# A graph attention layer and a relational layer: queries kept as three 16-bit parts, joined steps, an earlier start of the projections, and fewer loads and releases in the last stage

## The edit

Each projected query is stored as three bfloat16 parts that add up to it (the second and third are made by VectorE in the projection stage), and the selecting one-hot matrix is bfloat16, so that one float32 product becomes three 16-bit products into the same accumulator. Products of queries and keys overwrite the keys in their slot; two steps share one reduction and one weighting; the lag of the weighing grows by one step. A new block's first sum multiplies the old accumulator by zero (`keep`), so accumulators and queries share memory. The one-hot row of a chunk's first node moves from VectorE to ScalarE, and the second MLP layer uses half as many, twice as wide, products. The first rows of x and the weights are loaded, and the first seven blocks normalised, while the edge tables are made; some tables are finished during the projections. In the last stage indices come eight groups at a time, slots are released in pairs, and TensorE computes the slot number once a step.

```diff
-        edge_tables(nc, t, src, dst, edge_type, edge_weight, dstrow_d, pens_d, line_d, src_d, rel_d, norm_d, past_d)
+        p = projection_tiles(nc)
+        edge_tables(nc, t, p, x, wq, wk, wv, src, dst, edge_type, edge_weight, dstrow_d, src_d, rel_d, norm_d, past_d)
         with ExitStack() as att_ctx:
-            att = att_ctx.enter_context(nc.sbuf_tensor("att", [P, BLOCKS, H, HD1], F32, side="right"))
-            with nc.sbuf_tensor("q", [P, BLOCKS, D], F32) as q:
-                node_projections(nc, t, q, att, x, wq, wk, wv, kv_d)
-                attend(nc, t, q, att, edge_attr, w1, b1, w2, b2, kv_d, mlp_d, dstrow_d, pens_d, line_d, src_d)
+            shelf = att_ctx.enter_context(nc.sbuf_tensor("shelf", [P, BLOCKS + 1, 3 * D], BF16, side="right"))
+            q = shelf[:, 1:BLOCKS + 1, :]
+            att = shelf[:, 0:BLOCKS, :].bitcast(F32)[:, :, 0:H * HD1]
+            node_projections(nc, t, p, q, att, x, kv_d, pens_d, line_d)
+            attend(nc, t, q, att, edge_attr, w1, b1, w2, b2, kv_d, mlp_d, dstrow_d, pens_d, line_d, src_d)
...
+            load_edges(0, dst, dst_i, dst_in)
+            load_batch(sp, p, x, 0)
+            load_edges(1, src, src_i, src_in)
+            load_edges(2, edge_type, typ_i, typ_in)
+            load_edges(3, flat_w, nrm_f, nrm_in)
+            for i, m in enumerate((wq, wk, wv)):
+                sp.dma_start(p["w"][:, :, i * D:(i + 1) * D], m.rearrange("(c p) n -> p c n", p=P)).then_inc(p["w_in"], 16)
...
+            dve.wait_ge(p["x_in"], 16 * X_LOADS)
+            for j in range(B):
+                nc.vector.bn_stats(p["stats"][:, j, :], p["xin"][:, j, :]).then_inc(p["stats_ready"], 1)
+            dve.wait_ge(p["stats_ready"], B)
+            for j in range(B):
+                nc.vector.bn_aggr(p["mv"][:, j, :], p["stats"][:, j, :]).then_inc(p["mv_ready"], 1)
...
+            def q_part(part, n):
+                return q[:, bass.ds(n, 1), part * D:(part + 1) * D].rearrange("p a d -> p (a d)")
+            def split(i, j):
+                n = B * i + j
+                first = isinstance(i, int) and i == 0
+                dve.wait_ge(q0_ready, n + 1)
+                nc.vector.scalar_tensor_tensor(out=qr[:, j, :], in0=qq[SLOT[j]][:, 0:D], scalar=HD ** -0.5, in1=q_part(0, n),
+                                               op0=ALU.mult, op1=ALU.subtract).then_inc(qr_ready, 1)
+                if not (first and j < 1):
+                    second(n - 1, (j - 1) % B)
+                if not (first and j < 2):
+                    third(n - 2, (j - 2) % B)
+            def second(n, j):
+                dve.wait_ge(qr_ready, n + 1)
+                nc.vector.tensor_copy(q_part(1, n), qr[:, j, :]).then_inc(q1_ready, 1)
+            def third(n, j):
+                dve.wait_ge(q1_ready, n + 1)
+                nc.vector.tensor_tensor(q_part(2, n), qr[:, j, :], q_part(1, n), ALU.subtract)
...
-            loaded(0)
-            for m in range(B):
-                moments(0, m)
-            aggregate(0, range(B))
-            invert(0)
-            for m in range(B):
-                normalise(0, m)
...
 SLOTS = 2 * R
-LATE = R + 3
+LATE = R + 4
 PICKS = 4
+DOTS = 2
+WEIGHS = 2
 HOTS2 = 2
 PASSES = STEPS // SLOTS

...
-        far_node = sb("far_node", [P, 2 * P])
-        pickT = sb("pickT", [P, PICKS, 2 * P])
+        far_node = sb("far_node", [P, 2 * P], BF16)
+        pickT = sb("pickT", [P, PICKS, 2 * P], BF16)
...
-        prod = sb("prod", [P, 2, D])
...
+            def first_of(c):
+                if not first(c):
+                    act.wait_ge(first_ready, c)
+                nc.scalar.activation(far_first[:, :], t["iota"][0:1, :], ACT.Abs, scale=-1.0,
+                                     bias=t["dst"][0:1, bass.ds(2 * R * c, 1)]).then_inc(far1_ready, 1)
+                act.wait_ge(far1_ready, c + 1)
+                if not first(c):
+                    act.wait_ge(line_down, c)
+                nc.scalar.activation(first_node[:, :], far_first[:, :], ACT.Relu, scale=-1.0,
+                                     bias=t["one"][0:1, 0:1]).then_inc(first_ready, 1)
...
-                for k in range(2):
-                    for g in range(U):
-                        last = nc.tensor.matmul(p_mlp[g * Q32:(g + 1) * Q32, k * P:(k + 1) * P], w2s[:, half, :],
-                                                hid[:, k, g, :], start=(half == 0 and k == 0), stop=(half == 1),
-                                                skip_group_check=True)
+                for g in range(U):
+                    last = nc.tensor.matmul(p_mlp[g * Q32:(g + 1) * Q32, 0:2 * P], w2s[:, half, :],
+                                            hid[:, :, g, :], start=(half == 0), stop=(half == 1), skip_group_check=True)
...
                 for k in range(2):
-                    last = nc.tensor.matmul(p_q[u % 2][:, k * D:(k + 1) * D], pickT[:, u % PICKS, k * P:(k + 1) * P],
-                                            q[:, bass.ds(b, 1), :], start=True, stop=True)
+                    for part in range(3):
+                        last = nc.tensor.matmul(p_q[u % 2][:, k * D:(k + 1) * D], pickT[:, u % PICKS, k * P:(k + 1) * P],
+                                                q[:, bass.ds(b, 1), part * D:(part + 1) * D].rearrange("p b d -> p (b d)"),
+                                                start=(part == 0), stop=(part == 2))
                 last.then_inc(q_done, 1)
...
-            def add_up(s, u):
+            def add_up(s, u, batch):
                 pe.wait_ge(hot_ready, s + 1)
-                pe.wait_ge(weighed, s + 1)
+                pe.wait_ge(weighed, batch + 1)
...
-                if not first(s):
-                    dve.wait_ge(dots_done, s)
-                nc.vector.tensor_tensor(prod[:, :, :], p_q[u % 2][:, :].rearrange("p (k d) -> p k d", k=2), rows[:, u, :, 0:D],
+                keys = rows[:, u, :, 0:D]
+                nc.vector.tensor_tensor(keys, p_q[u % 2][:, :].rearrange("p (k d) -> p k d", k=2), keys,
                                         ALU.mult).then_inc(prod_done, 1)
-                dve.wait_ge(prod_done, s + 1)
-                if u % R == 0 and not (isinstance(s, int) and s < 2 * R):
-                    dve.wait_ge(score_done, n * 2 + u // R - 1)
-                nc.vector.tensor_reduce(dots[:, x, :, u % R, :], prod[:, :, :].rearrange("p k (h c) -> p k h c", h=H),
-                                        AX.X, ALU.add).then_inc(dots_done, 1)
+                if (u + 1) % DOTS == 0:
+                    a, r = u + 1 - DOTS, (u + 1 - DOTS) % R
+                    dve.wait_ge(prod_done, s + 1)
+                    if r == 0 and not (isinstance(s, int) and s < 2 * R):
+                        dve.wait_ge(score_done, n * 2 + u // R - 1)
+                    nc.vector.tensor_reduce(dots[:, x, :, r:r + DOTS, :].rearrange("p k r h -> p r k h"),
+                                            rows[:, a:u + 1, :, 0:D].rearrange("p s k (h c) -> p s k h c", h=H),
+                                            AX.X, ALU.add).then_inc(dots_done, 1)
...
-                nc.vector.tensor_scalar(first_node[:, :], t["iota"][0:1, :], t["dst"][0:1, bass.ds(2 * s0, 1)], None,
-                                        ALU.is_equal).then_inc(link, 1)
...
             def weigh(s, u, c, x):
-                if u % R == 0:
+                r = u % R
+                if r == 0:
                     dve.wait_ge(wgt_ready, c + 1)
-                v = rows[:, u, :, D:KV].rearrange("p k (h c) -> p k h c", h=H)
-                nc.vector.tensor_tensor(v, v, wgt[:, x, :, u % R, :].unsqueeze(3).to_broadcast([P, 2, H, HD1]), ALU.mult).then_inc(weighed, 1)
+                v = rows[:, u:u + WEIGHS, :, D:KV].rearrange("p s k (h c) -> p (s k) h c", h=H)
+                w = wgt[:, x, r:r + WEIGHS, :, :].rearrange("p r k h -> p (r k) h").unsqueeze(3).to_broadcast([P, 2 * WEIGHS, H, HD1])
+                nc.vector.tensor_tensor(v, v, w, ALU.mult).then_inc(weighed, 1)
...
-                to = acc[:, bass.ds(b, 1), :]
-                nc.vector.tensor_tensor(to, to, sums[u % 2][:, 0:KV - D].unsqueeze(1), ALU.add).then_inc(added, 1)
+                to = att[:, bass.ds(b, 1), :].rearrange("p b e -> p (b e)")
+                nc.vector.scalar_tensor_tensor(out=to, in0=to, scalar=t["keep"][:, bass.ds(s, 1)], in1=sums[u % 2][:, 0:KV - D],
+                                               op0=ALU.mult, op1=ALU.add).then_inc(added, 1)
...
-                    if is_step(s - LATE):
+                    if is_step(s - LATE) and (u - LATE) % WEIGHS == 0:
                         v = u - LATE
                         weigh(s - LATE, v % SLOTS, 2 * i + v // R, (v // R) % 2)
...
     ctx, sb, ps, sem = phase(nc)
     with ctx:
         onehot = sb("m_oh", [P, HOTS, 2, P])
-        idx = sb("m_idx", [P, PAIRS_IN_RING, 4], I32)
+        idx = sb("m_idx", [P, 2, 2 * HALF], I32)
...
-        idx_in = sem("m_idx_in", PAIRS_IN_RING)
+        idx_in = sem("m_idx_in", 2)
...
             def body(i):
```

(118 more changed lines are left out.)

228 lines of the change are left out of this document (123 added, 105 removed).

## The program it belongs to

```python
h = relu(layernorm(x))
Q, K, V = h @ Wq, h @ Wk, h @ Wv                     # 8 heads of 32
score = (Q[dst] * K[src]).sum(-1) / sqrt(32) + relu(efeat @ W1 + b1) @ W2 + b2
alpha = segment_softmax(score, dst)
x = x + segment_sum(alpha * V[src], dst) @ Wo + bo
h = relu(layernorm(x))
msg = (h @ weight[rel])[src] * norm * sigmoid(h @ gate_weight[rel])[src]
out = x + relu(segment_sum(msg, dst))
```

## Baseline

| what | value |
|---|---|
| median of 3 runs | 6577.47 us (6575.93 to 6584.35) |
| profiled execution | 6580.9 us, span 6579.0 us |
| granted TensorE clock, mean | 0.861 |
| TensorE / VectorE / ScalarE / GpSimd busy | 4883.7 / 3438.0 / 3315.2 / 3294.1 us |
| moved by DMA | 929.54 MB, mean 141 GB/s |

### One profiled run, no edit

The page is one execution under the profiler, slowest core; times in us unless marked ns, Lnnn a source line. Parts: engine busy times, 40 slices in busy tenths (PEclk is TensorE's granted clock), DMA queues, the critical chain, the costliest instruction groups (busy, mean ns, idle before and its releaser), DMA issues. The chain is left out here.

```text
span 6579.0 us, 116413 instructions
## 1 busy us (share of the span) xinstructions
PE 4883.7 (74%) x22948; PEld 3005.9 (46%) x22949; DVE 3438.0 (52%) x7946; ACT 3315.2 (50%) x8031; POOL 3294.1 (50%) x3311
## 2 busy tenths in 40 slices
PE   5798888889989889898889999444444455455555
PEld 3455555555555555555544444223333333333333
DVE  3277787777777777787843333222222222222224
ACT  2377777777777777777644444222222222222222
POOL 0155555555555555555610000566666666666665
PEclk8899999999999999999899999666666667666767
DMA  3466676666666666667644444333332333333333
GB/s 94 143 177 190 194 192 184 190 184 190 189 190 188 191 191 188 186 189 193 187 138 140 141 141 141 100 86 85 85 85 84 86 86 86 84 85 87 86 84 112
DMA packets 624257, 929.54 MB, mean 141 GB/s; under 512 B 158510, under 2 KB 460736, under 8 KB 624193
## 3 DMA queue, kind: packets, MB, share of 16 engines
q0 software_dynamic: 208384, 648.75, 35.0%
q1 hardware_dynamic: 415808, 280.06, 14.7%
HBM read 795.60 MB, written 132.88 MB: 141 GB/s over the span
## 5 line engine op out<-in xcount | busy, mean ns | idle before, releaser
L919 POOL DMA_INDIRECT kv_rows<-kv_d,idx x1664 | 1739.7, 1045 | 1314.1 <-PE sums L1096 831.6
L1678 PE MATMUL m_sums<-m_rows,m_oh 128*128 x3328 | 1197.7, 519 | 1236.7 <-issue 979.4
L1616 POOL DMA_INDIRECT m_rows<-msg_d,m_idx x1568 | 1502.8, 958 | 939.0 <-issue 430.8
L1660 ACT ACTIVATE m_rows<-m_rows,m_norm 128x256 f32<-128x256 f32 x1568 | 710.8, 500 | 1714.5 <-DMA m_rows<-msg_d,m_idx 1577.2
L1678 PEld LDWEIGHTS m_sums<-m_rows,m_oh 128*128 128x128 f32 x3328 | 819.4, 262 | 1615.3 <-issue 1480.9
L1701 DVE TENSOR_TENSOR agg<-agg,m_sums 128x256 f32 x832 | 350.3, 421 | 1752.4 <-DMA kv_rows<-kv_d,idx 872.1
L1096 PE MATMUL sums<-kv_rows,onehot 128*128 128x264 f32 x3328 | 960.3, 412 | 187.4 <-ACT onehot L976 167.3
L1057 PE MATMUL p_q<-q,pickT 128*128 x3328 | 910.3, 397 | 30.5 <-DVE prod L1146 11.6
L1096 PEld LDWEIGHTS sums<-kv_rows,onehot 128*128 128x128 f32 x3328 | 577.4, 193 | 610.0 <-issue 329.2
L939 ACT ACTIVATE hid<-p_hid,b1s 128x512 f32<-128x512 f32 x784 | 495.4, 683 | 461.5 <-PE p_hid L1035 385.3
L1057 PEld LDWEIGHTS p_q<-q,pickT 128*128 128x128 f32 x3328 | 629.0, 195 | 216.6 <-issue 129.0
(11 more groups left out here) (184 smaller groups left out, 3861.1 us busy)
## 6 DMA issues: line engine op xcount, KB each, us to landing
msg_d<-msg SPq DMA_DIRECT2D x196, 512.0 KB, 3.2
dsts<-dstrow_d SPq DMA_DIRECT2D x416, 128.0 KB
ef_raw<-in_edge_attr_dram SPq DMA_DIRECT2D x195, 256.0 KB
kv_rows<-kv_d,idx POOLq DMA_INDIRECT x1664
m_rows<-msg_d,m_idx POOLq DMA_INDIRECT x1568
kv_d<-kvo SPq DMA_DIRECT2D x49, 260.0 KB
pens<-pens_d SPq DMA_DIRECT2D x104, 96.2 KB
emlp<-mlp_d SPq DMA_DIRECT2D x104, 64.0 KB
```

The lines of the kernel that those rows point to most:

```text
L919: pool.indirect_dma_start(rows[:, u, k, :], None, kv_d[:, :], bass.IndirectOffsetOnAxis(idx[:, half, c:c + 1], 0)).then_inc(gathered[u], 16)
L1616: pool.indirect_dma_start(rows[:, u, k, :], None, msg_d[:, :], bass.IndirectOffsetOnAxis(idx[:, u // 2, c:c + 1], 0)).then_inc(gathered[u] ...
L1660: last = nc.scalar.activation(rows[:, u, k, :], rows[:, u, k, :], ACT.Copy, scale=norm[:, bass.ds(2 * g + k, 1)])
L1678: last = nc.tensor.matmul(sums[u % BANKS][:, 0:D], onehot[:, u % HOTS, k, :], rows[:, bass.ds((groups + RING - 1) & (RING - 1), 1), k, :]. ...
```

## Forecast, written ahead of the run

It took TensorE to lead attention, VectorE and ScalarE close behind, and GpSimd's gathers and waits to set the last stage: 6,577 - 280 - 370 - 40 = 5,887 us, predicted 5,890, range 5,690 to 6,170.

## Timing with the edit

The edit hardly moved the run time (+0.37%).

The changed kernel takes 6599.68 us (median of 30 runs, 6565.63 to 6627.9) where the kernel before takes 6575.49 (30 runs): a ratio of 1.0037, interval 1.0027 to 1.0047. It is slightly slower, and outside the predicted range. Its profiled execution took 6591.31 us, span 6589.5, mean granted clock 0.859.

A forecast was written before the change was run, and what follows sets the result against it.

The forecast's parts named there:

- Attention: 280 us off: Attention stage: TensorE leads, so three 16-bit passes selecting queries, at 0.70 to 0.80 us a step, take 280 us off.
- VectorE: 130 us off, lets it keep up: Attention stage: joined reductions and weightings halve 832 start-ups each, 130 us off VectorE, mostly letting it keep up.
- Last stage: 370 us off: Last stage: fewer index loads and paired releases cut GpSimd's 392 and 78 us of waits, 370 us off.
- The floor of 1,960 us: Last stage: 1,568 gathers, each 958 ns plus 0.3 us until the next, need at least 1,960 us.
- Start: 40 us off: Start stage: x rows load early, removing a 77 us wait; query split adds VectorE work; 40 us off.
- The slower way: Attention: late gathered rows cost VectorE 500 us; last stage saves nothing; about 6,750 us; chance of slower 0.04.

## Looking back

### Why the prediction was wrong

The forecast was 5,890 us, 690 less than before; measured is 24 us more. Of its three terms only the smallest held.

**The main cause.** In the attention stage the change takes work off TensorE and VectorE but orders and issues the rest so that the engines wait for each other more; in the last stage it takes loads off SyncE, which was not what held the gathers. The table has the length of a chunk of eight attention steps (mean distance of every eighth query selection in a steady stretch of 1,600 us) and TensorE's share of it. "No gathers" means that all gathers after the first 16 slots are left out and later steps work on old rows. "Not joined" has one reduction and one weighting a step again; "float32" has each query whole and one float32 product again.

| kernel | chunk, us | TensorE busy | TensorE idle |
|---|---|---|---|
| before | 29.37 | 26.36 | 3.01 |
| after | 30.07 | 24.52 | 5.55 |
| after, not joined | 29.17 | 25.00 | 4.17 |
| after, float32 queries | 29.29 | 25.90 | 3.39 |
| after, not joined and float32 (other session) | 28.08 | 25.83 | 2.25 |
| before, no gathers | 24.95 | 24.92 | 0.03 |
| after, no gathers | 25.89 | 23.84 | 2.05 |
| after, not joined, no gathers (other session) | 24.66 | 23.76 | 0.90 |

The change cuts 1.8 us of TensorE's work and adds 2.5 us of idle time: +0.7 us a chunk, 73 us over 104 chunks, which is what attention got longer (74). Undoing the joining alone gives 86 us of attention back and the whole kernel runs at 0.988 of the time before; undoing the three parts alone gives 78 us and 0.989; undoing both gives 0.981, in another session, in which the kernel before was faster too (6,472 us), so that only the ratio is compared. So these two parts of the change together lost about 2.3% (0.981 against 1.0037), and the rest of the change, which was not taken apart further, gains about 1.9%.

**"Attention: 280 us off."** The step said that TensorE leads, so that time taken off its products comes off the stage. The product fell from 910 to 706 us, 0.85 us a step against an estimate of 0.70 to 0.80, so it saved 204 us and not 240 to 330. What failed above all is the inference from a busy share of 899 in 1,000. It would hold in a stage that TensorE alone bounds, and without gathers the kernel before is one: busy 1,598 of 1,600 us, attention 2,645 us. With gathers it took 3,082. Of the 4.4 us that a chunk is longer with gathers, 3.0 are TensorE's idle time and 1.4 are longer busy time for the same products. The Trainium skill says on the page "Perfetto Trace Analysis", section "Identifying the Most-Contended Engine", that the matmul's busy share is not a good measure of how close TensorE is to its roofline. This case agrees: the same products were busy 26.4 us a chunk with gathers and 24.9 without.

How gathers cost time in attention shows at the other engines. With gathers ScalarE's copy of the edge MLP's output starts a median 2.0 us after the modelled end of TensorE's product, without them 0.3 us after; ScalarE stands idle for it 192 us in 1,600, and ahead of 93 of the 164 us that TensorE is idle there in the kernel before. TensorE's register operations last as long with gathers as without in this stage (33 and 43 ns in the mean for the two kinds), unlike in the last stage. So in these waits what is late is the word that TensorE is done, and not its instructions. That the same holds for the rest of what gathers cost in attention is not shown.

**"VectorE: 130 us off, lets it keep up."** The size held: one joined reduction or weighting takes 1,220 or 1,241 ns against two of 686 or 694, which is 63 and 62 us, 125 in sum. That VectorE would keep up by it is what failed: the saving was given back by order. The last scores of a chunk now wait for two products (of queries and keys) and one long reduction, and TensorE, which transposes these scores for the softmax, waits with them. Without gathers that shows undisturbed: TensorE waits 22 us for the reduction, 41 for the softmax behind it and 21 for the joined weighting in 1,600 us, VectorE waits 75 us for TensorE, and the stage is 101 us longer than before's. With the joining undone TensorE's longest wait is 32 us for another part of the softmax, those for the reduction and the part behind it are gone, and the stage is 25 us shorter than before's. There the cut in TensorE's products does pay, but VectorE, busy 1,509 of 1,600 us, is right behind. Even without gathers the smaller product could not bring 280 us: by the table TensorE's busy time is then only 1.1 to 1.2 us a chunk lower, some 110 to 120 us over the stage, while the row of the product alone fell by 204 us.

**The three parts of a query.** With gathers in flight they cost 78 us of attention beside joined steps, and about 0.7% of the kernel where steps are not joined (0.988 against 0.981, over two sessions), although TensorE's busy time is smaller. The forecast put no cost on them in attention. They need three register operations for addresses a step in place of one; in the kernel after, 0.34 us in the mean lie from the start of the first to the end of the last, where the one operation takes 0.05 us before and 0.10 with the float32 product put back. That this is the reason is argued from the trace and was not isolated; without gathers the same three take 0.32 us, and there TensorE is idle only 0.9 us a chunk once steps are not joined. The splitting of queries belongs to the start stage, and it does not explain the loss: without it the start was 8 us longer, not shorter (224.1 against 216.1 us), with a clearing by GpSimd in its place.

**"Last stage: 370 us off."** The step took GpSimd's 392 us of waiting for SyncE's releases as the cost of SyncE's loads. A release, though, waits for TensorE's sums. With a quarter of the index loads SyncE is early and waits at least 655 us for the sums in 2,000 us of the stage (171 before), and GpSimd's wait for releases, over the whole stage, is 444 us. TensorE in turn waits for no engine during 851 of these 2,000 us (801 before): while gathers run back to back its register operations take 0.70 us in place of 0.03 to 0.05, until the ring is full and GpSimd stops. With the gathers left out, the stage takes 1,077 us in the kernel before and 1,076 in the one after, and of some 1,000 such long operations about 20 are left, all while the first slots are still being gathered. The floor of 1,960 us from GpSimd's own rows was right as a floor (1,499 busy and 452 between instructions after). The run without gathers takes that floor away too, so it does not price the slow operations; that the 470 us above the floor are theirs is read from the chain of waits, from GpSimd over SyncE to TensorE. TensorE's stream, 6,987 register operations and loads, is the same before and after the change.

**"Start: 40 us off."** Held: 49.8 us, with the first wait for rows of x down from 76.6 to 16.5 us.

**The slower way.** It was put as gathered rows that come too late for VectorE. They did not: VectorE's wait at the product of queries and keys was 84.8 us before and is 78.7 after, of which for gathered keys 33.4 and 22.5. The kernel got slower by waits between TensorE, VectorE and ScalarE instead: in 1,600 us TensorE's wait for the edge MLP's hidden layer on ScalarE went from 8 to 84 us and that for the softmax's maximum on VectorE from 18 to 50.

What stays open: how gathers slow the register operations in the last stage and hold up TensorE's word to the others in attention, whether the two are one thing, and how much of the parts' cost is their register operations and how much their place in the order.

### What to carry to other kernels

Before a wait is booked as a gain, follow its releaser one step further back: here, in the last stage, GpSimd waited for SyncE, SyncE for TensorE, and TensorE for nothing but its own slow instruction stream, so relieving SyncE moved the wait and not the end. Where two engines pass work back and forth in order, joining two steps saves a start-up and delays the first result that the other engine needs; at the end of a chunk, where the other engine has nothing else to do, that delay is the price, here 86 us. A busy time that a profile row loses is not yet time on the path: the row of the product lost 204 us, TensorE as a whole some 110 to 120 where nothing else held it. A kernel with one suspect taken out (here the gathers) tells in one run which engine would bound a stage, and should come before products are made smaller.

### What the runs showed of the hardware

- While GpSimd's indirect gathers run back to back in the last stage, register operations of TensorE's sequencer take 0.70 to 0.72 us in episodes (1,026 of 6,987 last 0.66 to 0.76 us before the change; without gathers 22, none of them after the first slots are filled). SyncE's do the same, VectorE's seldom (113 of 4,359, its semaphore waits counted), ScalarE's and GpSimd's never.
- In attention TensorE's register operations are as short with gathers as without (33 and 43 ns in the mean for two kinds, kernel before), but ScalarE's copy of one of its products starts a median 2.0 us after the product's modelled end, against 0.3 without gathers (kernel before; after the change 1.0 against 0.7). Where VectorE stood idle for a sum, it began a median 1.6 us after the sum before and 1.2 after the change, against 0.15 and 0.17 without gathers. Leaving the gathers out took 436 us off the stage before and 409 after.
- TensorE's granted clock in a stretch of the last stage was 0.67 to 0.68, a mean between the levels of 1.2 and 2.4 GHz, while it was busy 94 to 95 of 200 us with idle gaps between sums; in the same stretch without gathers it was busy 181 us and had 1.00, and a sum's matmul took 406 ns against 514 to 519.
- A 128-column weight load took 99 ns in bfloat16 and 195 ns in float32 for the query selection. The Trainium skill states on the page "TensorE: Matmul & The Clock Gate", section "Weight-path perf modes — Fast Weight Load (FWL) and DoubleRow", that 128 weights of any type but float32 load faster; these rows agree.
